# VectorE adds the turned even part from PSUM, in place of ScalarE copies and GpSimd additions

**Profiler page.** One profiled execution on the slowest core, in us unless ns is written; L12 is line 12 of the kernel. 1 busy time (PEld: TensorE's weight loads), 2 busy tenths in 40 slices (PEclk: granted clock), 3 DMA queues, 4 the chain that ended last, 5 costly groups with the idle time before them and its releaser, 6 DMA issues.

```text
span 3568.6 us, 45781 instructions
## 1 busy us (share of the span) xinstructions
PE 3199.1 (90%) x17184; PEld 2352.7 (66%) x17184; DVE 2837.0 (79%) x3465; ACT 1919.3 (54%) x3091; POOL 434.3 (12%) x264
## 2 busy tenths in 40 slices
PE   5599998989989899899999989899898998989979
PEld 4357586675866758576575766758667585775848
DVE  6779787797877888787797877978779787788843
ACT  4555746556464563655546465564655646456452
POOL 0002020020201203011020200202012030110202
PEclk9799999999999999999999999999999999999989
DMA  4347566565665665656466565666556666565566
GB/s 143 98 161 225 189 196 199 166 207 193 201 194 172 211 203 183 218 179 202 162 222 191 190 198 167 214 194 206 188 172 204 207 191 196 176 202 188 189 184 200
DMA packets 539354, 676.37 MB, mean 190 GB/s; under 512 B 46944, under 2 KB 440320, under 8 KB 539136
## 3 DMA queue, kind: packets, MB, share of 16 engines
q1 hardware_dynamic: 539136, 673.46, 59.4%
HBM read 404.90 MB, written 268.44 MB: 189 GB/s over the span
## 4 chain that ended last, share of the span: by engine, by line
DVE 48%; PE 36%; ACT 9%; issue 6%; DMA 1%; SPq 0%; DVEq 0%; ACTq 0%
DVE xr L974 28%; PE pslot L531 24%; DVE xs L1182 8%; PE pgram L694 3%; PE pslot L574 2%; DVE fxl L961 2%; PE pslot L612 2%; ACT fxh L750 2%; DVE fxl L1168 2%; ACT xr L763 2%; PE pslot L680 2%; DVE Z L1117 2%; DVE Z L1115 2%; ACT padded L755 2%; PE pslot L727 1%
## 5 line engine op out<-in xcount | busy, mean ns | idle before, releaser
L974 DVE SCALAR_TENSOR_TENSOR xr<-padded,dw_sb,xr 128x1024 f32<-128x1024 f32 x1024 | 1447.5, 1463 | 1.5
L516 POOL TENSOR_TENSOR xs<-xs,turned 128x512 f32<-128x512 f32 (+1 forms) x256 | 433.1, 1692 | 3125.3 <-ACT turned L838 3099.8
L837 ACT ACTIVATE turned<-pslot 128x504 f32<-128x504 f32 (+1 forms) x256 | 148.2, 579 | 695.1 <-PE pslot L531 695.1
L1182 DVE SCALAR_TENSOR_TENSOR xs<-pslot,po_b,xs 128x512 f32<-128x512 f32 x512 | 358.6, 740 | 161.0 <-PE pslot L531 161.0
L961 DVE TENSOR_TENSOR fxl<-xs,fxh 128x1024 fp32r<-128x1024 f32 x256 | 306.0, 1218 | 213.3 <-ACT fxh L750 213.2
L750 ACT ACTIVATE fxh<-xs 128x1024 fp32r<-128x1024 f32 x256 | 267.6, 1057 | 362.4 <-PE pslot L531 361.0
L531 PE MATMUL pslot<-fxh,wrh 128*128 128x512 f32 x1024 | 421.9, 412 | 39.8 <-DVE fxl L961 39.4
L531 PE MATMUL pslot<-fxh,pwh 128*128 128x512 f32 x1024 | 425.9, 416 | 0.0
L531 PE MATMUL pslot<-fxl,pwh 128*128 128x512 f32 x1024 | 414.7, 405 | 0.0
L531 PE MATMUL pslot<-fxh,pwl 128*128 128x512 f32 x1024 | 412.6, 403 | 0.0
L531 PE MATMUL pslot<-fxl,wrh 128*128 128x512 f32 x1024 | 407.8, 398 | 0.0
(11 more groups left out here) (104 smaller groups left out, 5042.6 us busy)
## 6 DMA issues: line engine op xcount, KB each, us to landing
xs<-in_x SPq DMA_DIRECT2D x128, 1024.0 KB, 5.9
xs<-in_x SPq DMA_DIRECT2D x480, 256.0 KB, 3.9
out_y<-xs SPq DMA_DIRECT2D x480, 256.0 KB, 2.8
rows_to_columns<-staged SPq DMA_DIRECT2D x256, 256.0 KB, 3.8
cols<-rows_to_columns SPq DMA_DIRECT2D x128, 512.0 KB, 3.5
columns_to_rows<-staged SPq DMA_DIRECT2D x128, 512.0 KB, 3.0
pix<-columns_to_rows SPq DMA_DIRECT2D x128, 512.0 KB, 4.8
xs<-in_x SPq DMA_DIRECT2D x32, 192.0 KB, 4.8
```

The lines of the kernel that those rows point to most:

```text
L516: nc.gpsimd.tensor_tensor(own, own, turned[:, half, :, 0:S * n], ALU.add).then_inc(even_in[half][i % 2], 1)
L837: nc.scalar.activation(dst[:, :, 0:n, 1:S], src[:, :, 3:(3 - n if n < 4 else None):-1, S - 1:0:-1], ACT.Copy)
L974: nc.vector.scalar_tensor_tensor(out=conv_out(t, j), in0=conv_view(t, j, tap), scalar=dw_sb[:, t, tap:tap + 1], in1=conv_out(t, j), op0=AL ...
L1182: add = nc.vector.scalar_tensor_tensor(out=xs[:, i % 2, o, :], in0=pslot[:, k, CH * m:CH * (m + 1)], scalar=po_b[:, o:o + 1], in1=xs[:, i ...
```

**Starting point.**

| | before |
|---|---|
| median of three runs | 3568.39 us |
| lowest, highest | 3561.79, 3573.65 us |
| the profiled execution | 3570.74 us |
| its span in the profile | 3568.6 us |
| PE busy | 3199.1 us (90%) |
| DVE busy | 2837.0 us (79%) |
| ACT busy | 1919.3 us (54%) |
| POOL busy | 434.3 us (12%) |
| chain that ended last, by engine | DVE 48%, PE 36%, ACT 9%, issue 6%, DMA 1% |

**Computes.**

```python
xr = relu(bn(depthwise_conv3x3(einsum('bchw,oc->bohw', x, reduce_w) + reduce_b) + dw_b))   # 256 channels
fft_feat = fft2(xr, norm='ortho')
qkv = fft_feat.reshape(B, 8, 32, H*W)
qn = qkv / maximum(norm(qkv), 1e-12)
attn = softmax((einsum('bhcn,bhdn->bhcd', qn, qn) * temperature).real)
out = ifft2(einsum('bhcd,bhdn->bhcn', attn, qkv.real), norm='ortho').real
g = sigmoid(relu(mean(xr) @ gate_w1.T + gate_b1) @ gate_w2.T + gate_b2)
fwm = ifft2(fft_feat * fft2(g * xr)).real
y = einsum('bchw,oc->bohw', concatenate([out, fwm]), post_w) + post_b + x
```

**Modification.** The copies to `turned` and GpSimd's additions are gone. VectorE adds the even part itself, from PSUM with reversed rows and columns, to the residual in `xs`, in two instructions for each half: column 0 (128x8) and columns 1 to 63 (128x504). `post_conv` now waits for this addition, not for a copy. The convolution taps in the output steps keep their number (29 an image), but not their places: before, one stood behind `P0` and three behind `P1` of a middle step; now one stands behind each of `E1`, `D4`, `P0` and `P1`. So step 0 has two taps (before: three), steps 1 to 6 four each, and step 7 has three (before: two).

```diff
-CONV_PER_POST = [1, 2] + [1, 3] * 6 + [1, 1]
+POST_TAPS = {"E1": 1, "D4": 1, "P0": 1, "P1": 1}
...
+def post_taps(u):
+
+    kind, i = u
+    return 0 if i == 0 and kind in ("E0", "E1") or kind == "D4" and i < 2 else POST_TAPS.get(kind, 0)
+
 def conv_before(p):
 
-    return min(sum(CONV_EARLY.values()) + sum(CONV_PER_POST[:p]), CONV_OPS * NCONV)
+    order = unit_order(True)
+    at = order.index((f"P{p % 2}", p // 2)) if p < 2 * NCH else len(order)
+    return min(sum(CONV_EARLY.values()) + sum(post_taps(u) for u in order[:at]), CONV_OPS * NCONV - ROW_TAPS)
...
 # GpSimd
-            def batch(b):
-                for i in range(NCH):
-                    n = 3 if i == 0 else 4
-                    for half in range(2):
-                        own = xs[:, i % 2, 2 * half:2 * half + 2, CH // 2:CH // 2 + S * n]
-                        pool.wait_ge(res_full[half][i % 2], res_count(i, b))
-                        pool.wait_ge(even_out, 2 * i + half + 1 + 2 * NCH * b)
-                        nc.gpsimd.tensor_tensor(own, own, turned[:, half, :, 0:S * n],
-                                                ALU.add).then_inc(even_in[half][i % 2], 1)
...
 # TensorE, post_conv
-                    pe.wait_ge(even_out, 2 * i + half + 1 + 2 * NCH * b)
+                    pe.wait_ge(even_in, 2 * i + half + 1 + 2 * NCH * b)
...
 # ScalarE
-                        if kind in ("E0", "E1"):
-                            half, n = int(kind[1]), 3 if i == 0 else 4
-                            act.wait_ge(even_mm, 2 * i + half + 1 + 2 * NCH * b)
-                            if i >= 1:
-                                act.wait_ge(even_in[half][(i - 1) % 2], (i - 1) // 2 + 1 + NCH // 2 * b)
-                            src = pslot[:, slot((f"P{half}", i), last), :].rearrange("p (m h w) -> p m h w", m=2, w=S)
-                            dst = turned[:, half].rearrange("p m (h w) -> p m h w", w=S)
-                            nc.scalar.activation(dst[:, :, 0:n, 1:S], src[:, :, 3:(3 - n if n < 4 else None):-1, S - 1:0:-1], ACT.Copy)
-                            nc.scalar.activation(dst[:, :, 0:n, 0], src[:, :, 3:(3 - n if n < 4 else None):-1, 0],
-                                                 ACT.Copy).then_inc(even_out, 1)
...
 # VectorE
+                def conv_post(u):
+
+                    for _ in range(post_taps(u)):
+                        conv_step(early[0], conv_base, centre_base, below)
+                        early[0] += 1
+
+                def add_mirrored(i, half):
+
+                    n = 3 if i == 0 else 4
+                    dve.wait_ge(res_full[half][i % 2], res_count(i, b))
+                    dve.wait_ge(even_mm, 2 * i + half + 1 + 2 * NCH * b)
+                    src = pslot[:, slot((f"P{half}", i), last), :].rearrange("p (m h w) -> p m h w", m=2, w=S)
+                    dst = xs[:, i % 2, 2 * half:2 * half + 2, CH // 2:CH].rearrange("p m (h w) -> p m h w", w=S)
+                    rows = slice(3, 3 - n if n < 4 else None, -1)
+                    nc.vector.tensor_tensor(dst[:, :, 0:n, 0], src[:, :, rows, 0], dst[:, :, 0:n, 0], ALU.add)
+                    nc.vector.tensor_tensor(dst[:, :, 0:n, 1:S], src[:, :, rows, S - 1:0:-1], dst[:, :, 0:n, 1:S],
+                                            ALU.add).then_inc(even_in, 1)
+
                 for u in (order_last if last else order):
                     kind, i = u
+                    if kind in ("E0", "E1"):
+                        add_mirrored(i, int(kind[1]))
+                        if not last:
+                            conv_post(u)
...
-                        if not last:
-                            p = 2 * i + half
-                            for n in range(conv_before(p), conv_before(p + 1)):
-                                conv_step(n, conv_base, centre_base, below)
-                            if p == 2 * NCH - 3:
-                                middle_rows(b + 1)
+                        if not last and (kind, i) == ("P1", NCH - 2):
+                            middle_rows(b + 1)
+                    if not last:
+                        conv_post(u)
```

More of the change, by code:

```diff
@@ L216, in build @@
         im = sb("im", [P, CH])
-        turned = sb("turned", [P, 2, 2, CH // 2])
         attn = sb("attn", [P, CT, P])
@@ L296, in build @@
         even_mm = sem("even_mm")
-        even_out = sem("even_out")
-        even_in = [[sem(f"even_in{h}{k}") for k in range(2)] for h in range(2)]
+        even_in = sem("even_in")
         small = sem("small")
@@ L507, in _ @@
             nc.gpsimd.memset(ones[:], 1.0).then_inc(cleared, 1)
-            def batch(b):
-                for i in range(NCH):
-                    n = 3 if i == 0 else 4
-                    for half in range(2):
-                        own = xs[:, i % 2, 2 * half:2 * half + 2, CH // 2:CH // 2 + S * n]
-                        pool.wait_ge(res_full[half][i % 2], res_count(i, b))
-                        pool.wait_ge(even_out, 2 * i + half + 1 + 2 * NCH * b)
-                        nc.gpsimd.tensor_tensor(own, own, turned[:, half, :, 0:S * n],
-                                                ALU.add).then_inc(even_in[half][i % 2], 1)
-            for b in range(B):
-                batch(b)
         @block.tensor
@@ L1177, in batch @@
                         dve.wait_ge(res_full[half][i % 2], res_count(i, b))
-                        dve.wait_ge(even_in[half][i % 2], i // 2 + 1 + NCH // 2 * b)
+                        dve.wait_ge(even_in, 2 * i + half + 1 + 2 * NCH * b)
                         wait(u)
@@ L1186, in batch @@
                         add.then_inc(emptied[k], 1)
-                        if not last:
-                            p = 2 * i + half
-                            for n in range(conv_before(p), conv_before(p + 1)):
-                                conv_step(n, conv_base, centre_base, below)
-                            if p == 2 * NCH - 3:
-                                middle_rows(b + 1)
+                        if not last and (kind, i) == ("P1", NCH - 2):
+                            middle_rows(b + 1)
+                    if not last:
+                        conv_post(u)
                 assert count[0] == SMALL_PER, count
-                assert last or early[0] == sum(CONV_EARLY.values())
+                assert last or early[0] == CONV_OPS * NCONV - ROW_TAPS, early
             for b in range(B - 1):
```

**Effect.** Change in run time: +2.3%.

The kernel after takes 3646.55 us (median of four runs, 3643.07 to 3651.67) against 3565.09 us for the kernel before (median of four as well): a ratio of 1.023, 95% interval 1.0205 to 1.0263. It is 81 us slower. Its profiled execution took 3649.66 us, with a span of 3647.5 us, 78.9 us more than before.

What follows compares the result with a forecast made beforehand. In the output steps a chain through E1, D4 and ScalarE replaces VectorE's work as the bound: 11.38 us a step, 0.58 us more, 52 us over six steps in 15 images; forecast 3620 us, between 3575 and 3665.

Steps and rivals of the forecast that it cites:

- E1: TensorE's even product in an output step, the start of the chain forecast at 4.92 us through E1, D4 and ScalarE.
- The contention: In the output steps, three taps took 1.88 us each beside GpSimd's additions, against 1.21 us; 2.0 us a step would go.
- The cost of the additions: On VectorE in each output step: two additions from PSUM, estimated at 0.83 us a half, 1.66 us a step.
- The chain: Six output steps an image: 4.92 us through E1, D4, ScalarE, then 6.46 us; 11.38 us a step, 52 us more.
- late loads: In the output steps, a residual load that lands late could hold the second addition and add more; no size given.
- Step 7: In step 7 of the output stage: gains a tap and additions and loses contention, about nothing.
- The way to the other side: In the output steps VectorE's work, not the chain, sets the step at 10.45 us; about 3537 us; faster 0.12.

**Why the direction was right and one term was missing.**

The prediction said slower, 3620 us, because in the output steps a longer chain would take the place of VectorE's work as what sets the step. The kernel went from 3565.09 to 3646.55 us, 81 us slower.

**The main cause.** The time was lost through the places of the instructions on VectorE, not through the additions that VectorE took over. With the additions kept and only two places changed (the tap behind D4, a piece of the next image's convolution, moved ahead of the additions of its step; in step 7 the copies and sums of the next image's middle rows moved behind the additions) the kernel took 3534.27 us, 112 us less than with the change as it is and about 1% less than the kernel before. The first place alone is worth 61 us (3585.64 us). The second adds 51 us, of which 41 us lie in step 7 and 9 us in stretches between the output stages, which stay unexplained.

**The contention, right.** The prediction read 1.88 us a tap beside GpSimd's additions, against 1.21 us elsewhere, as 2.0 us a step lost to GpSimd. With GpSimd's additions cut to one pixel and all else as before, three taps fell from 5.72 to 3.67 us at the same place. The Trainium skill (SBUF — State Buffer, "Who interferes with whom") has it that a VectorE instruction with two SBUF inputs contends with a GpSimd instruction that reads SBUF; the tap reads `padded` and `xr` and the trace agrees. The same section calls the ports that the two share an exclusive lock; here GpSimd's two additions of a step span 3.5 us and VectorE lost 2.0 us, so VectorE was not held for the whole of them.

**The cost of the additions, a little high.** It was put at 0.83 us a half and 1.66 us a step; with the tap moved ahead of them, they start 0.67 us apart, 1.33 us a step. This changed nothing, since VectorE's work no longer set the step.

**The chain, right.** It was forecast at 4.92 us from P1's residual (VectorE's addition that frees the PSUM slot) through E1 and D4 (TensorE's even product and inverse transform) and ScalarE's fxh to VectorE's fxl, and 6.46 us behind that, 11.38 us a step. The usual step of the kernel after is 11.31 us, and fxl starts 4.97 us behind the start of the taps (2063.72 - 2058.75), and 6.35 us follow. The new places of the taps alone, with the copies on ScalarE and the additions on GpSimd, gave 11.30 us as well. With the tap behind D4 moved off the chain the step fell to 10.68 us. The mean of the kernel after, 11.40 us, holds 0.09 us more than the usual step, which comes from late loads: the second addition waits for its residual, usually 0.5 to 1 us (hidden behind ScalarE), now and then 1.6 us and more (not hidden: the step with a wait of 1.74 us took 11.9 us). The prediction had named this and not priced it. Six steps in 15 images came to 56 us, where it had 52.

**Step 7, the step that failed.** The prediction said that step 7 "gains a tap and additions and loses contention, about nothing", which weighs VectorE's work only. Measured were 1.62 us in each of 15 images, 24 us. VectorE's work was not what set it: between the residuals of P1 of steps 6 and 7 there are three taps after the change and four before it (the tap gained stands behind the last residual), and this work with the additions comes to about 10.4 us, against 12.2 us before (with the additions put first, a step 7 of 12.52 us held 2.15 us of waiting). The change made TensorE's product in step 7 wait for an addition on VectorE, in front of which the middle rows and a tap of the next image stand; before, ScalarE made the copy it waited for and had nothing in front. TensorE stood 4.0 to 5.1 us in every image, and then ran mostly eight matmuls at 1.2 GHz, 0.43 us apart where 0.23 us is usual. These slow starts cost about 1.6 us, as much as the whole loss of the step. The wait without the lower clock would thus by estimate have cost next to nothing against 12.23 us before; no run parts the two. With the wait at 0.68 us the clock stayed at 1.00. The Trainium skill (TensorE: Matmul & The Clock Gate, "Wait — 56ns, not 53.3ns?") states starts 426.7 ns apart at N = 512 for the cold array and 215.7 ns for the warm one: the trace agrees on the first, and for the second it has 0.23 us, which holds here. Moving the middle rows behind the additions, together with the tap moved off the chain, brought step 7 to 10.92 us. Moving them and the tap behind P1 of step 6, in the change as it is, brought only 12.57 us, since the second addition then waited 2.2 us in the mean for its residual.

The forecast of 3620 us lay near the result because the steps 1 to 6 carry most of the loss and were sized well; the 24 us of step 7 were missing from it.

**The way to the other side.** The prediction named 10.45 us a step, from VectorE's work alone, as the strongest way to be faster. No run's steps were that short in the mean: the last image, which has no taps, takes 10.68 us a step before and after, from TensorE's products and the residual of P1 between them. The three variants that relieved VectorE or the chain (the tap moved, with and without the new order of step 7, and GpSimd's additions cut) all stopped at 10.68 us. Before, the steps stood at 10.77 us, so relief in steps 1 to 6 could bring only 0.1 us each; the gain that was to be had lay in step 7 (12.23 to 10.14 us without GpSimd's additions).

**What to carry to other kernels.**

An instruction that moves to another engine joins that engine's queue: ask for each consumer what stands in front of it there, in every stage and not only in the repeated one; 4 us of work for later stood ahead of an addition that TensorE waited for. Where an engine does filler work in a loop, put it where that engine would wait anyway, never behind the instruction that the longest chain between engines has just released; one tap of 1.2 us a step, moved from behind to ahead, was worth 61 us. And read the floor of a loop from a stretch that has the other engines' work and not the filler (here the last image) before you price a relief.

**What the runs showed of the hardware that I had not expected.**

The same instructions between two output stages took 137.7 us in some images of the kernel before and 141.7 us in others. The windows of two such stretches, image 0 first, then image 1 (busy us and count of PE, PEld, DVE, ACT, POOL; granted clock; DMA share; GB/s), both 0 to 20 us and 80 to 100 us behind the end of the output stage:

```profile
345.10:365.10 20.00, 15.52 (x105) 9.00 (x106) 17.63 (x20) 16.71 (x25) 0.00 (x0) 0.85 0.75 227
...
425.10:445.10 20.00, 18.82 (x78) 8.54 (x76) 19.35 (x28) 12.87 (x15) 0.00 (x0) 1.00 0.50 173
```

```profile
559.80:579.80 20.00, 15.90 (x96) 9.50 (x95) 16.28 (x19) 15.58 (x24) 0.00 (x0) 0.75 0.68 213
...
639.80:659.80 20.00, 18.43 (x68) 8.78 (x68) 17.77 (x26) 12.45 (x15) 0.00 (x0) 0.91 0.47 158
```

In the longer one TensorE's granted clock is lower (0.75 against 0.85, 0.91 against 1.00). I take this for the reason, but it is not shown: no run isolates it, and the traces don't tell which came first, the lower clock or the waits around it. It bears on how differences of 10 to 20 us are read here: the kernel before ranged from 3544 to 3580 us over all its runs, the variants whose stretches were alike by 3 to 5 us only.
